# First attention and the convolutions behind it, issued in an order written out for each engine

**Profiler page.** One profiled execution on the slowest core, in us unless ns is written; L12 is line 12 of the kernel. 1 busy time (PEld: TensorE's weight loads), 2 busy tenths in 40 slices (PEclk: granted clock), 3 DMA queues, 4 the chain that ended last, 5 costly groups with the idle time before them and its releaser, 6 DMA issues.

```text
span 235.1 us, 5061 instructions
## 1 busy us (share of the span) xinstructions
PE 200.7 (85%) x1868; PEld 141.3 (60%) x1868; DVE 172.6 (73%) x486; ACT 119.7 (51%) x292; POOL 88.3 (38%) x104
## 2 busy tenths in 40 slices
PE   8879998799997799999986679999988798876832
PEld 5568777688663245454463446867885776664421
DVE  2489485733399999999789879497775868816785
ACT  3343633435878897986065636335242344453431
POOL 7002408110047799998423064400002566522000
PEclk9999999999999999999999999999999999997696
DMA  6999950000079988300000001400000000000001
GB/s 213 389 427 409 418 242 4 3 0 0 8 216 377 233 96 96 56 1 0 0 3 0 0 0 50 133 0 3 0 0 3 0 4 3 3 3 3 0 0 45
DMA packets 9224, 20.23 MB, mean 86 GB/s; under 512 B 736, under 2 KB 5472, under 8 KB 8176
## 3 DMA queue, kind: packets, MB, share of 16 engines
q1 hardware_dynamic: 8912, 19.78, 27.2%
q10 hardware_dynamic: 288, 0.13, 0.2%
HBM read 17.52 MB, written 2.38 MB: 85 GB/s over the span
## 4 chain that ended last, share of the span: by engine, by line
PE 39%; POOL 17%; DVE 16%; issue 16%; ACT 7%; DMA 3%; SPq 1%; POOLq 0%; DVEq 0%; ACTq 0%
PE bank L1299 32%; POOL region L496 9%; POOL diff L520 6%; DMA ctx_T_sb<-ctx_T 3%; PE bank L1723 3%; PE bank L1402 2%; DVE diff L897 1%; DVE ext L1260 1%; DVE ext L1261 1%; DVE neg_max L889 1%; DVE region L1275 1%; PE bank L1316 1%; ACT region L676 1%; POOL region L485 1%; DVE region L1129 1%
## 5 line engine op out<-in xcount | busy, mean ns | idle before, releaser
L1054 DVE TENSOR_TENSOR_SCAN region<-region,bank 128x512 f32<-128x512 f32 x32 | 37.1, 1203 | 0.9 <-ACT region L690 0.8
L1299 PE MATMUL bank<-region,early_sb 128*128 128x512 f32 x64 | 33.8, 621 | 3.2 <-POOL region L496 2.1
L578 ACT ACTIVATE region<-bank 128x512 f32<-128x512 f32 x32 | 18.6, 594 | 21.7 <-PE bank L1402 21.5
L1299 PE MATMUL bank<-ones 128*128 128x256 bf16 x198 | 28.5, 300 | 1.1 <-POOL ones L432 1.0
L1299 PEld LDWEIGHTS bank<-ones 128*128 128x128 bf16 x198 | 20.6, 107 | 8.0 <-issue 2.2
L536 ACT ACTIVATE lnv<-mv,eps_col 128x1 f32<-128x1 f32 x24 | 7.0, 291 | 31.6 <-DVE mv L819 21.2
L690 ACT ACTIVATE region<-region,a_neg 128x508 f32<-128x508 f32 x32 | 21.1, 708 | 2.3 <-DVE region L1054 1.2
L1402 PE MATMUL bank<-early_sb,diff 128*128 128x128 f32 x128 | 18.8, 280 | 3.8 <-POOL diff L520 3.2
L1299 PE MATMUL bank<-ctx_T_sb,region 128*32 128x128 f32 (+1 forms) x160 | 20.7, 341 | 1.1 <-DMA ctx_T_sb<-ctx_T 0.7
L520 POOL TENSOR_TENSOR diff<-region,neg_max 128x512 f32<-128x512 f32 x15 | 15.5, 1044 | 12.4 <-DVE neg_max L908 12.4
L453 POOL TENSOR_TENSOR xb<-x,rows_sb 128x512 f32<-128x512 f32 x3 | 3.8, 1266 | 39.0 <-DVE x L1179 27.9
(11 more groups left out here) (234 smaller groups left out, 412.1 us busy)
## 6 DMA issues: line engine op xcount, KB each, us to landing
ctx_sb<-ctx SPq DMA_DIRECT2D x4, 1024.0 KB, 23.9
ctx_T_sb<-ctx_T SPq DMA_DIRECT2D x3, 1024.0 KB, 10.3
late_sb<-late SPq DMA_DIRECT2D x1, 2416.0 KB, 17.3
bias_scratch<-bias_vec SPq DMA_DIRECT2D x1, 2040.0 KB, 25.3
ctx_T_sb<-ctx_T SPq DMA_DIRECT2D x2, 512.0 KB, 5.9
diff<-c_scratch SPq DMA_DIRECT2D x4, 256.0 KB, 6.2
x<-c_scratch SPq DMA_DIRECT2D x4, 256.0 KB, 6.4
region<-bias_scratch SPq DMA_DIRECT2D x1, 1024.0 KB, 5.6
```

The source lines that it names most:

```text
L578: done(act.activation(probs_T[:, w % (2 * NG)].rearrange("p h q -> p (h q)"), step_bank(w)[:, :], ACT.Exp, scale=1.0 if w < 16 else -1.0), ...
L1054: done(dve.tensor_tensor_scan(state[:, k % 3, :], decay[:, k % NDA, :], bank[3 + k % 3][:, :], 0.0, ALU.mult, ALU.add), "state")
L1299: return pe.matmul(dst, lhsT, rhs, start=start, stop=stop)
```

**Timings so far.**

- time, median of 3: 236.97 us (236.45 to 237.11)
- the profiled execution: 236.94 us, its span 235.1 us
- PE busy: 200.7 us, 85%
- DVE busy: 172.6 us, 73%
- ACT busy: 119.7 us, 51%
- POOL busy: 88.3 us, 38%
- mean granted clock of TensorE: 0.977

**Reference program.**

```python
x = x + xattn(layernorm(x), ctx, ctx)       # 16 heads of 8, 4 x 128 queries, 2048 keys
                                            # head h sees the keys k with k % 16 == h
x = x + mamba(layernorm(x))                 # xr = x @ W_in; xi, res = split(xr)
                                            # u = silu(causal conv of 4 taps over xi + conv_b)
                                            # dbc = u @ W_x; delta = softplus(dbc[:8] @ W_dt + b_dt)
                                            # scan over 128 tokens, 256 channels x 16 states
                                            # y = (C h + u * D) * silu(res); y @ W_out
x = x + swiglu_quantised(layernorm(x))
x = x + gated_xattn(layernorm(x), ctx)
x = x + self_attention(layernorm(x))        # with a relative position bias
x = x + mlp_int8(layernorm(x))
```

**Change tried.** The loop over steps is kept for the later self attention alone, as `second_attention`. The first one gets a list of calls for each of the three engines, `first_attention`, in which the order is free; it reaches to the end of the gate and convolution products. Scores are made for four groups at a time, in six PSUM banks instead of five. Convolution and gate products go batch by batch, into banks that collect three batches, with the last batch in banks of its own; ScalarE applies the activations to three batches at once and then to the last. The products that kept the array busy ahead of the head sums are left out. The sums of the three weight magnitudes come later, the maxima of the other two weights behind the attention on VectorE, and one transposed block is copied by VectorE instead of ScalarE. The arithmetic is the same.

```diff
 LAG = 2
-RING = 5
+FIRST_BANKS = (0, 1, 2, 3, 4, 7, 0, 1, 2, 3, 4, 7, 1, 0, 2, 3)
 LATER_BANKS = (2, 3, 4, 0, 1, 2, 7, 6, 3, 4, 0, 1, 2, 7, 6, 3)
...
-CHANNELS = {17: [(0, 0)], 18: [(0, 1)], 19: [(0, "gates"), (1, 0)], 20: [(1, 1)], 21: [(1, "gates")]}
-SSM_GROUPS = [(0, 2, [(1, 0), (1, 2 * P)], (0, 0)), (2, 3, [(2, 0), (2, P)], (2, 2 * P)),
-              (3, 4, [(3, 0), (5, 0)], (4, 0))]
+EARLIER = NB - 1
+CONV_BANKS = [(4, 7), (0, 5)]
+GATE_BANKS = (2, 3)
+LAST_GATE_BANK = 1
...
-            return bank[w % RING if w < 4 * NB else LATER_BANKS[w - 4 * NB]]
+            return bank[(FIRST_BANKS + LATER_BANKS)[w]]
...
```

On ScalarE:

```diff
+            def channel_inputs(last, hf):
+
+                cols = slice(EARLIER * P, T) if last else slice(0, EARLIER * P)
+                src = bank[CONV_BANKS[1][hf]][:, 0:P] if last else bank[CONV_BANKS[0][hf]][:, 0:EARLIER * P]
+                act.wait_ge(S["conv_ps"], DH * (NB if last else EARLIER) - DH + hf + 1)
+                done(act.activation(u[:, hf, cols], src, ACT.Silu, bias=C("conv_b", hf)), "u")
+            def first_attention():
+                keys_values(1)
+                for t in range(4):
+                    exponentials(t)
+                inverse(0)
+                keys_values(2)
+                exponentials(4)
+                exponentials(5)
+                exponentials(6)
+                keys_values(3)
+                exponentials(7)
+                exponentials(8)
+                rsqrt_var(1, 0)
+                exponentials(9)
+                inverse(1)
+                exponentials(10)
+                exponentials(11)
+                for i in range(3):
+                    magnitudes(i)
+                inverse(2)
+                copy_xn_T(1, 0)
...
-            attention(0)
-            channel_inputs(0)
-            channel_inputs(1)
-            gates(0)
-            gates(1)
-            channel_inputs(2)
-            gates(2)
+            first_attention()
+            for hf in range(DH):
+                channel_inputs(False, hf)
+                gates(hf)
+            channel_inputs(True, 0)
+            last_gates()
+            channel_inputs(True, 1)
```

On VectorE:

```diff
+            def first_attention():
+                maximum_of(0)
+                maximum_of(1)
+                difference(0)
+                difference(1)
+                dve.wait_ge(S["pads"], 1)
+                keys_values(0)
+                maximum_of(2)
+                maximum_of(3)
+                difference(2)
+                difference(3)
+                queries(0, 1)
+                keys_values(1)
+                queries(0, 2)
+                queries(0, 3)
+                maximum_of(4)
+                maximum_of(5)
+                difference(4)
+                difference(5)
+                maximum_of(6)
+                scaled(0)
+                difference(6)
+                maximum_of(7)
+                difference(7)
+                added(0, 0)
+                keys_values(2)
+                moments(1, 0)
...
+                normed(1, 2)
+                weight_sums()
+                scaled(3)
+                added(0, 3)
+                moments(1, 3)
+                normed(1, 3)
+                copy_last_turned()
...
+            reduce_weight(3)
+            reduce_weight(4)
+            weight_maxima()
             dve.wait_ge(S["dbc_ps"], 1)
             done(dve.tensor_copy(bc_f32[:, :], bank[6][0:BC, :]), "bc_f32")
+            weight_inverses()
```

On TensorE:

```diff
+            def convolved(b, hf):
+
+                last = b == NB - 1
+                pe.wait_ge(S["xnT_sb"], NB + b + 1)
+                pe.wait_ge(S["probs_T_sb"], 14 if last else 12)
+                if last:
+                    pe.wait_ge(S["x_ready"], NB)
                 pe.wait_ge(S["w_tap"], CONV)
+                at = bank[CONV_BANKS[last][hf]][:, 0 if last else b * P:P if last else b * P + P]
                 for j in range(CONV):
+                    ins = mm(at, w_tap[:, j, hf * P:hf * P + P], xn_pad[:, b, j:j + P], j == 0, j == CONV - 1)
                 done(ins, "conv_ps")
...
-                    keep_warm(FILLS["heads"], 5)
...
-                if ph == 0 and t >= RING - 1:
-                    pe.wait_ge(S["probs_T_sb"], t + 2 - RING)
+                if ph == 0 and b >= 1:
+
+                    pe.wait_ge(S["probs_T_sb"], t - 2)
...
+            def first_attention():
+                scores(0, 0, NG)
+                turn_xn(0, 0, 2)
+                pe.wait_ge(S["k_sb"], 2)
+                done(mm(kv_bank(0, 1)[:, 0:P], C("bv").to_broadcast([P, P]), ident), "v_bias_ps")
+                turn_xn(0, 0, 3)
+                turn_values(0)
+                pe.wait_ge(S["xnT_sb"], NB)
+                done(mm(bank[5][:, P:T], E("wqT"), xn_T[:, P:T]), "q_ps")
+                keys_values(1)
+                turn_diff(0)
+                turn_diff(1)
+                turn_values(1)
+                turn_diff(2)
+                turn_diff(3)
+                scores(0, NG, NG)
+                heads(0, 0)
+                keys_values(2)
+                turn_diff(4)
+                turn_diff(5)
+                project(0, 0)
+                turn_values(2)
+                turn_diff(6)
+                scores(0, 2 * NG, NG)
+                keys_values(3)
+                turn_diff(7)
+                turn_diff(8)
+                turn_values(3)
+                turn_diff(9)
+                heads(0, 1)
+                scores(0, 3 * NG, NG)
+                turn_diff(10)
+                turn_diff(11)
+                project(0, 1)
+                heads(0, 2)
+                turn_xn(1, 1, 0)
+                turn_diff(12)
+                turn_diff(13)
+                convolved(0, 0)
+                turn_diff(14)
+                project(0, 2)
+                turn_diff(15)
+                convolved(0, 1)
+                weight_sums()
+                heads(0, 3)
+                turn_xn(1, 1, 1)
+                gates(0)
+                turn_xn(1, 1, 2)
+                convolved(1, 0)
+                project(0, 3)
+                convolved(1, 1)
+                gates(1)
+                convolved(2, 0)
+                gates(2)
+                turn_xn(1, 1, 3)
+                convolved(2, 1)
+                convolved(3, 0)
+                gates(3)
+                convolved(3, 1)
...
             turn_xn(0, 0, 0)
-            turn_xn(0, 0, 1)
             pe.wait_ge(S["xnT_sb"], 1)
             done(mm(bank[5][:, 0:P], E("wqT"), xn_T[:, 0:P]), "q_ps")
+            turn_xn(0, 0, 1)
...
-            attention(0)
...
+            first_attention()
+            pe.wait_ge(S["xnT_sb"], 2 * NB)
+            pair_of_maxima()
+            small_rows(0, EARLIER)
+            done(small_rows(EARLIER, NB), "dbc_ps")
+            spread_maxima()
```

More of the change, by code:

```diff
@@ L615, in attention, with second_attention @@
+            def second_attention():
+                for t in range(4 * NB):
+                    if t >= LAG:
+                        exponentials(16 + t - LAG)
+                    if due(t, VALUES) is not None:
+                        inverse(NB + due(t, VALUES))
+                    if by_hand(t, RSTD) is not None:
+                        rsqrt_var(5, by_hand(t, RSTD))
+                    if t in (1, 3, LAST_QK):
                         self_keys((1, 3, LAST_QK).index(t) + 1)
-                    if ph == 1 and t == LAST_TURN:
+                    if t == LAST_TURN:
@@ new lines, in first_attention @@
+            def first_attention():
[25 more added lines that the diff above has]
+                moments(1, 0)
+                maximum_of(8)
+                maximum_of(9)
+                difference(8)
+                difference(9)
+                maximum_of(10)
+                keys_values(3)
+                difference(10)
+                maximum_of(11)
+                difference(11)
+                normed(1, 0)
+                scaled(1)
+                maximum_of(12)
+                maximum_of(13)
+                added(0, 1)
+                difference(12)
+                difference(13)
+                maximum_of(14)
+                maximum_of(15)
+                difference(14)
+                scaled(2)
+                difference(15)
+                moments(1, 1)
+                added(0, 2)
+                normed(1, 1)
+                moments(1, 2)
+                normed(1, 2)
[5 more added lines that the diff above has]
+                copy_last_turned()
@@ L1310, in turn_xn @@
                     if b == 0:
+                        pe.wait_ge(S["v_sb"], NB)
+                    elif b == 1:
                         pe.wait_ge(S["w_scaled"], 1)
+                elif n == 0 and b >= 1:
+                    pe.wait_ge(S["xnT_sb"], b)
                 elif b >= 2:
@@ L1381, in channels, with gates @@
                 done(ins, "conv_ps")
+            def gates(b):
+                last = b == NB - 1
+                pe.wait_ge(S["xnT_sb"], NB + b + 1)
```

(20 more changed lines are left out.)

284 lines of the change are left out of this document (102 added, 182 removed).

**Predicted.** The prediction took TensorE, run in one fixed order, as the bound ahead of the state loop. Terms of 2.5, 1.5 and 1.3 us summed to 5.3 us of 236.97, forecasting 231.6 us, between 229.4 and 234.9.

**Effect.** The kernel now needs 4.1% less time.

The kernel after takes 228.32 us (median of 4 runs, 226.71 to 230.24), the kernel before, run beside it, 237.04 us. The ratio is 0.9594, with a 95% interval of 0.9539 to 0.9649: 8.7 us less, where 5.4 us less was forecast. The times of one and the same kernel lie some 4 us apart here, and the slower executions mostly show a lower mean granted clock of TensorE (0.968 at 226.71 us, 0.944 at 230.24 us); this is why, in what follows, the start of the state loop's first scan in the trace is used beside the times. The times given are medians of all executions of a kernel, while the ratios and their intervals leave out the slow ones, those over 1.5% above the fastest of their kernel.

The account below looks back on a forecast made before the run.

Parts of the forecast that it names:

- TensorE sets the pace, with short stalls: Between 12 and 68 us, ahead of the state loop, TensorE in one fixed order was taken as the bound.
- The order, 1.5 us: Over three batches' head sums, scores four strips at a time and query maskings filling a VectorE hole: 1.5 us less.
- The warm-up products, 2.5 us: Four groups of 0.82 us each ahead of the head sums go; one hidden behind a wait, three counted: 2.5 us less.
- The end of the stage, 1.3 us: Last normalisation to small projections on VectorE, 6.94 us: activations in one piece, weight maxima out of product order, 1.3 us less.
- What is kept to the end: Later stages have the same instructions, so what is gained ahead of the state loop should reach the end whole.
- The slower way: Ahead of the state loop, late VectorE differences stall TensorE and its clock falls without warm-up products: about 239 us; slower, chance 0.08.

**Why the prediction was wrong, and right in its direction.**

The first attention and the convolutions behind it got a call order of their own on each engine. The forecast was 231.6 us, between 229.4 and 234.9, against 237 us before; measured were 228.3 us (ratio 0.9594, 0.9539 to 0.9649). Faster was right, the amount was too small: 5.4 us forecast, 8.7 measured. It isn't the size alone that failed: the wrong engine was taken for the bound, and the two terms that were too large hid part of what the third one lacked.

**The main cause.** The gain is the order, and what it buys is VectorE's idle time. Everything new in banks, pieces of convolution and activations, but with the calls in the old order and the warm-up products kept, took 238.15 us (ratio 1.0049, 0.9985 to 1.0112), no faster than before, and its state loop began its first scan at 69.05 us; the same kernel with the new order took 230.22 us and began it at 61.26 us. So the order alone is 7.8 of the 8.9 us that the first scan moved (69.30 to 60.43). Between these two kernels VectorE's work up to the last head sums is nearly the same (27.3 and 26.9 us from 10 us on) and its idle time falls from 12.4 to 5.0 us; between the kernel before and the kernel after it falls from 11.2 to 4.7 us. Three waits of up to 2.4 us, 4.6 us in all, for the turned values of the next batch are in the kernel before and gone in the kernel after. In the old order VectorE had finished the maxima and differences of what it had been given, and waited while the chain went on over other engines: head sums on TensorE and their inverse on ScalarE, VectorE's own scaling, then projection, scores and turned values on TensorE, in one batch with ScalarE's copy of the keys ahead of the scores. In the new order a batch's four groups of scores are there before the head sums of the batch before, query maskings stand ahead of the second batch's maxima, and from 20 to 27 us the chain of waits runs on VectorE alone.

**"TensorE sets the pace, with short stalls"** failed, and it is the step on which the rest hung. I read 9.38 of 10 us busy as a bound. With nothing changed but the scores of the old order made four groups at a time, TensorE had 3.9 us less to do up to the last head sums and these came at 49.79 instead of 49.65 us, the kernel at 238.48 us (ratio 1.0014 to before). TensorE was on the chain in part only: in the kernel before, the products of its common helper are 38% of the chain of waits from 22 to 50 us. The scores that stand on that chain got no shorter either, since four groups take as long (1.17 us) as the pair whose place they took (1.16 us); that this is why the rest was worth nothing fits the run, but was not tested by itself. The Trainium skill has the pattern under "TensorEngine Tiling (Array Packing)", Performance Considerations: tiling speeds TensorE up, but not the emptying of PSUM, which may then be the bottleneck. The run agrees in so far as TensorE's 3.9 us were worth nothing. It doesn't show the emptying as the bottleneck: VectorE, whose maxima and differences read those banks, stood idle for 12.6 of 39.8 us there and waited for values that came late.

**The order, 1.5 us.** This is the term that was mis-sized; it measured 7.8 us. I took TensorE's idle time in one stretch of 10 us (1.94 us) as what an order could win. That idle time did fall by just 1.5 us (4.16 to 2.69 us up to the last head sums), but the length fell by 8.8 us, because TensorE's busy time was not a fixed amount of work either: it fell by 7.3 us, of which 3.3 us are the warm-up products and about 3.9 us the scores. Score products for four groups at once take 1.17 us, as long as those for a pair before; the change shows them plainly and I hadn't costed them. Even so that alone brought little: in the old order nothing, and undone in the new order it cost 0.4 us up to the first scan, with times too wide to decide (230.17 us, ratio 0.9499 to 0.978).

**The warm-up products, 2.5 us.** Too much for the kernel before: left out of it they changed nothing that can be measured (ratio 1.0017, 0.9976 to 1.0058; 0.9 us up to the first scan), since TensorE then waited anyway, for 1.97 us at the third head sums. Put back into the kernel after they cost 0.8 us up to the scan; its times rose by more (230.22 us, 1.9 us by the medians), so how much of the 2.5 us they are worth in the new order stays open.

**The end of the stage, 1.3 us.** It measured 0.6 us (6.94 to 6.32 us from the last normalisation to the small products), and 0.4 us of that came with the old order too. Counted from the last head sums it was 12.58 and 12.22 us, so 0.4 us less. The place of the first batch's convolutions, which I had counted as harmful ahead of the head sums, was worth nothing that can be measured: with both halves of the first batch moved behind them the kernel took 229.71 us and its first scan started at 60.29 us.

**What is kept to the end** was right: 8.9 us at the first scan, 8.9 us at the start of the self attention, 8.9 us in the span.

**The slower way,** a clock lost with the warm-up products, did not come in any size. The kernel after does run at half clock from 56 to 59 us, at a cost of 0.2 to 0.3 us. With all its calls in the old order and waits that are too strict the clock was lost in several places and the kernel took 245.95 us. The sums of the forecast are slightly off: 236.97 less 5.3 is 231.7 us and not 231.6, and with two stalls of 2 us and 4 us more at half clock the slower way comes to 239.7 us and not 239.

**No single call that was tried carries the order.** Putting back the last batch's late keys alone lengthened the stretch from the second to the third head sums from 6.2 to 9.8 us, with an unexplained gap of 1.57 us on TensorE and half clock in it. In one trace each, the old order up to the first projection alone cost 1.9 us at the first scan, the old order around the third head sums 1.2 us (3.75 us by the medians), the two together 6.8 us, partly through half clock. In the other direction, two changed distances in the old loop (projection a step later, keys a step earlier) gave 2.2 us at the scan and a ratio of 0.9933 (0.9902 to 0.9964), and VectorE's waits for turned values fell from 4.6 to 2.7 us, while early keys and four groups at a time in the old order gave nothing (239.64 us). Which calls make up the 7.8 us, and in what shares, stays open: the shares depend on what else is in place. Open too is how much of the losses of the part orders is waiting and how much is clock.

**What to carry to other kernels.**

An engine that is 90% busy bounds a stage only if the chain of waits stays on it. Where the chain hops between engines, look at the idle time of the engine that the hops come back to: here it was VectorE, idle for 11 of 40 us, and the new order won 6.5 us of that. In this kernel it helped to give that engine its next batch of work before a chain of small steps across engines begins, and the gain came with the lists of all three engines together: parts of the new order laid into the old one gave a quarter of the gain (two distances) or nothing (early keys and four groups at a time). And before counting removed filler or halved work as gain, look whether the engine would wait right behind it.

**What the runs showed of the hardware.**

Score products on 32 rows of the array each: sixteen instructions for two groups of rows take 1.16 us, thirty-two for four groups 1.17 us.

The same stage can run at either of TensorE's two clocks without a change in the instructions. In the self attention, after 2 us in which TensorE worked 0.81 us, one execution of the kernel after stayed at 1.00 (2.4 GHz) and another fell to 0.50 (1.2 GHz) for over 6 us, and the piece took 25.01 or 27.55 us. These 2.5 us compare with 4.3 us between the lowest and the highest time of that kernel.

Whether a fall comes also depends on small things ahead of it. Both traces of the kernel after, and a third whose instructions are the same up to there, have one near 56 us. With six more warm-up products ahead of each of the head sums there is none; but there is none either, without these products, with the scores in pairs, with the first convolutions moved, or with a part of the calls in the old order. So what brings it on is not known.
